# Graph attention layer: the last two row units move between the second block's masks and its scores

**Profile.** One profiled execution on the slowest core, in us unless ns is written; L12 is line 12 of the kernel. 1 busy time (PEld: TensorE's weight loads), 2 busy tenths in 40 slices (PEclk: granted clock), 3 DMA queues, 4 the chain that ended last, 5 costly groups with the idle time before them and its releaser, 6 DMA issues. The chain is left out here.

```text
span 1720.7 us, 46494 instructions
## 1 busy us (share of the span) xinstructions
PE 1593.7 (93%) x17016; PEld 492.6 (29%) x17016; DVE 1419.5 (82%) x4490; ACT 1297.3 (75%) x1425; POOL 1169.9 (68%) x1092
## 2 busy tenths in 40 slices
PE   6989999999999999999999999999999999999986
PEld 3422222323223232323323232232323232232313
DVE  6888989887998889887899879997898879998701
ACT  4547878788787878778787878778787877878783
POOL 4945487569856798558865789567874698567541
PEclk9879999999999999999999999999999999999998
DMA  7710046202460045400452035500462024500000
GB/s 211 184 50 2 2 134 123 69 2 61 130 129 15 2 117 131 84 2 26 147 109 53 2 97 130 106 2 12 136 127 59 2 63 140 105 2 2 8 1 13
DMA packets 174176, 119.85 MB, mean 70 GB/s; under 512 B 140238, under 2 KB 154447, under 8 KB 173948
## 3 DMA queue, kind: packets, MB, share of 16 engines
q1 hardware_dynamic: 163196, 108.49, 26.1%
q10 hardware_dynamic: 10752, 8.39, 1.7%
HBM read 77.25 MB, written 6.04 MB: 48 GB/s over the span
## 5 line engine op out<-in xcount | busy, mean ns | idle before, releaser
L817 DVE CUSTOM_DVE_ANT_0 masked_out<-ring_ps,row_mask 128x512 bf16<-128x512 f32 x2048 | 1312.6, 688 | 143.5 <-PE ring_ps L1039 102.4
L782 ACT ACTIVATE probs<-score_ps,score_scale 128x1024 f32<-128x1024 f32 x1024 | 1089.0, 1112 | 334.7 <-PE score_ps L1210 326.7
L564 POOL TENSOR_TENSOR probs<-probs,keep 128x1024 int32<-128x1024 int32 x256 | 605.0, 2364 | 281.4 <-ACT probs L782 269.9
L1103 PE MATMUL pv_ps<-probs,v_ones 128*17 128x512 f32 x4096 | 543.6, 598 | 4.4 <-POOL probs L564 3.3
L1039 PE MATMUL ring_ps<-k_stack,q_stack 51*64 51x512 f16 x4096 | 485.7, 397 | 15.1 <-DVE row_max L817 14.4
L1210 PE MATMUL score_ps<-q_stack,k_stack 51*64 51x512 f16 x4096 | 374.0, 391 | 19.7 <-ACT probs L782 0.3
L1195 PE MATMUL score_ps<-mask_t,ident_bf 64*64 64x512 bf16 x3072 | 281.3, 388 | 49.6 <-ACT probs L782 31.6
L1039 PEld LDWEIGHTS ring_ps<-k_stack,q_stack 51*64 51x64 f16 x4096 | 164.9, 104 | 493.1 <-DVE row_max L817 443.4
L1210 PEld LDWEIGHTS score_ps<-q_stack,k_stack 51*64 51x64 f16 x4096 | 117.3, 104 | 217.6 <-PE score_ps L1195 185.9
L817 DVE DVE_READ_ACCUMULATOR2_ANT row_max<- 128x1 f32 x2048 | 170.4, 83 | 0.0
L1195 PEld LDWEIGHTS score_ps<-mask_t,ident_bf 64*64 64x64 bf16 x3072 | 91.5, 105 | 211.2 <-ACT probs L782 163.0
(11 more groups left out here) (121 smaller groups left out, 811.7 us busy)
## 6 DMA issues: line engine op xcount, KB each, us to landing
adj_in<-adj SPq DMA_DIRECT2D x128, 512.0 KB, 4.2
q_stack<-q_dram SPq DMA_DIRECT2D x42, 64.0 KB
mask_t<-row_mask SPq DMA_TRANSPOSE x128, 3.4
xq<-xnT_dram ACTq DMA_DIRECT2D x8, 256.0 KB, 2.6
x_res<-x ACTq DMA_DIRECT2D x8, 256.0 KB, 4.5
out<-rows ACTq DMA_DIRECT2D x8, 256.0 KB, 2.5
xnT_dram<-attn ACTq DMA_DIRECT2D x4, 256.0 KB, 3.7
xnT_dram<-halves ACTq DMA_DIRECT2D x4, 256.0 KB, 2.1
```

Source lines behind the costliest of these rows:

```text
L564: nc.gpsimd.tensor_tensor(view, view, keep[:, KEPT.index(m), :].unsqueeze(1).broadcast_to([128, 2, TILE]), ALU.mult).then_inc(probs_masked, 1)
L782: nc.scalar.activation(probs[:, (2 * g + n) % SLOTS, :], score_ps[:, half:half + 2, :].rearrange("p a n -> p (a n)"), ACT.Exp, scale=score ...
L817: nc.vector.tensor_tensor_reduce(out=masked_out[:, place % 3, :], in0=ring_ps[:, place % 3, :], in1=row_mask[:, j, ch * 512:(ch + 1) * 512 ...
L1103: last = nc.tensor.matmul(pv_ps[32 * k:32 * k + HD + 1, :], v_ones[:, block_of(g, b), 2 * p + a, :], probs[:, (2 * g + b) % SLOTS, a * TIL ...
```

**Timings so far.**

| | before |
|---|---|
| median of three | 1720.45 us |
| profiled execution, its time | 1722.52 us |
| its span | 1720.7 us |
| TensorE busy | 1593.7 us, 93% |
| VectorE busy | 1419.5 us, 82% |
| ScalarE busy | 1297.3 us, 75% |
| GpSimd busy | 1169.9 us, 68% |
| exponentials' idle time before, released by scores | 326.7 us |
| row maxima's idle time before, released by row units | 102.4 us |

**Reference program.**

```python
def ref(x, adj, w_qkv, w_proj, b_proj, w1, b1, w2, b2, g1, be1, g2, be2):   # x 4096x128, adj 4096x4096
    qkv = (layer_norm(x, g1, be1) @ w_qkv).reshape(n, 3, 8, 16)
    q, k, v = qkv[:, 0], qkv[:, 1], qkv[:, 2]
    scores = einsum('nhd,mhd->hnm', q, k) * 16 ** -0.5
    scores = where(adj != 0, scores, -inf)
    attn = softmax(scores, axis=-1)
    x = x + einsum('hnm,mhd->nhd', attn, v).reshape(n, 128) @ w_proj + b_proj
    h2 = layer_norm(x, g2, be2)
    return x + gelu(h2 @ w1 + b1) @ w2 + b2
```

**Modification.** In a plain-block step the last two row units, which stood behind the second block's scores, now stand between that block's masks and its scores. Masked steps keep their order, and so do steps of an iteration without scores. Nothing is added or removed.

```diff
                 for g in range(STEPS):
-                    for x in range(UNITS // 2):
-                        row(g, x)
+                    row(g, 0)
+                    row(g, 1)
                     if c and pool_step(g):
+
                         scores(g, 0)
                         masks(g, 1)
+                        row(g, 2)
+                        row(g, 3)
                         scores(g, 1)
                     elif c:
                         masks(g, 0)
                         masks(g, 1)
                         scores(g, 0)
                         scores(g, 1)
-                    for x in range(UNITS // 2, UNITS):
-                        row(g, x)
+                        row(g, 2)
+                        row(g, 3)
+                    else:
+                        row(g, 2)
+                        row(g, 3)
```

**Estimate beforehand.** It took TensorE's own order plus round trips to ScalarE and VectorE as the bound; 0.09 us over 256 steps gives 23 us, partly hidden to about 14 us, so 1734 us, range 1704 to 1756.

**Outcome.** Change in run time: +1.0%.

The changed kernel takes 1738.46 us (median of four, 1737.97 to 1739.63), against 1720.95 us for the kernel before in the same session: 17.5 us more, a ratio of 1.0102 with a 95% interval of 1.0088 to 1.0115.

The account below looks back on a forecast made before the run.

Parts of the forecast that it names:

- a gap of about 0.24 us lay between masks and scores: Plain-block step, second block: TensorE issues nothing for about 0.48 us less 0.24 us of matmul issue, losing about 0.24 us.
- the two units would not fit into it: Moved row units, also 0.24 us: the fourth needs the first's bank from VectorE, about 861.23, so scores wait until 861.47.
- the round trip of 1.34 us: Masked step: from first rows at 862.68 to the last row unit's weight load, released by VectorE, at 864.02.
- each such step would grow by about 0.09 us: Plain-block steps: value products at 861.79 against 861.70; over 256 steps, 23 us in all before any hiding.
- a ScalarE fill hides part of it: Plain-block steps where a ScalarE fill follows: its own wait hides part of the 0.09 us growth; no separate size given.
- the average over 256 steps would be 0.05 to 0.06 us: All 256 plain-block steps (32 of 64 steps, eight tiles): estimated average growth 0.05 to 0.06 us, about 14 us in all.
- a later exponential of the second block would add to it: Second block of plain-block steps: its exponential on ScalarE comes later by 0.2 us or more, counting against the change.
- The way to a faster kernel: ScalarE frees mask banks later, fourth unit already free: 0.24 us saved in about half of 256, about 1690 us; faster: 0.27.

**Why the prediction was right, and where its terms were off.**

A plain-block step is one whose first block gets no mask on TensorE; a masked step has masks for both blocks. A ScalarE fill is a small extra job for ScalarE whose matmuls stand ahead of the value products in some steps.

**The main cause.** TensorE works its list in order, and the fourth row unit of a step needs a bank that VectorE frees only 1.34 us after the step's first unit was issued. Before, that wait ran beside the second block's scores; the change put the scores behind it. With only that wait added ahead of the scores, and no row unit moved, the kernel took 1740.1 us, against 1738.46 us for the change and 1721 us for the kernel before. With only the unit that doesn't wait moved, it took 1718.12 us. So the wait makes the loss, and the place of the row units does not.

**That a gap of about 0.24 us lay between masks and scores** was right. With VectorE's maxima halved, so that the bank was free in time, the changed order started the value products 1.76 us into a step instead of 1.98 us and took 1671.78 us against 1688.7 us. The gap was worth 1.0% there, with the units ready for it. The masks also started later in that pair, 0.94 us into the step instead of 0.77 us; in the 22 steps where they started before 0.60 us the changed order still lost 0.14 us each.

**That the two units would not fit into it** was right, by the round trip of 1.34 us read from the masked step behind it: in the step that the forecast worked out, the fourth unit's weights load 1.33 us after the first unit (865.83 to 867.16).

**That each such step would grow by about 0.09 us, from 1.81 to 1.90 us at the value products**, was right for that step: they start at 1.89 us (865.83 to 867.72), and the step grew from 2.79 to 2.87 us. As a size for all steps it was too small. The 139 plain-block steps with no ScalarE fill grew by 0.12 us on average (404.3 to 421.1 us together). Two things had been left out. In 31 steps the masks start under 0.60 us after the first unit, so the scores were done early, and the fourth unit waited for VectorE at 1.35 us before the change as well, with the value products at 1.69 us; now the four matmuls of the scores come between, and they start at 1.90 us, 0.22 us later. And in 49 of the 139 the fourth unit waits over 1.40 us, as in the step where VectorE first does a 0.18 us reduction and the unit starts at 1.51 us; those steps grew by 0.18 us on average. Where neither held and the masks started by 0.82 us, 31 steps grew by 0.10 us each, as forecast.

**That a ScalarE fill hides part of it** was right, and it hides nearly all: the 103 plain-block steps with such a fill before the value products grew by 0.8 us together. In 61 of them, where the fill is a small transposition of maxima, the value products start at a median of 1.93 us in both traces: the fill waits for the first block's exponential, which the change doesn't move.

**That the average over 256 steps would be 0.05 to 0.06 us, 14 us in all**, came out as 17.5 us. The count was off: the last 21 steps of the last tile have no row units, so 245 steps are changed, and 17.5 us are 0.071 us each. The nearness is partly luck: the average was an estimate that counted neither the steps with a fill nor those with early masks, and the misses work against each other, more loss than thought in 139 steps and almost none in 103.

**That a later exponential of the second block would add to it** did not show as time. The second block's scores did start 0.22 us later on average (1.24 to 1.46 us into a step with no fill), but the masked steps took 715.4 us against 715.7 us. In 29 of them the second masks started 0.27 us later and the step grew by 0.27 us; 40 others shrank by 0.20 us each.

**The way to a faster kernel**, that ScalarE frees the mask banks so late that the fourth unit is ready anyway, holds in part: in the 40 steps whose masks start after 0.82 us the change costs 0.01 us each, and 30 of them, with no extra VectorE work, get 0.05 us shorter. They were too few, and they gained a fifth of the 0.24 us: the masks start at 0.89 us in them, while a fourth unit that is free at 1.34 us needs no wait only behind masks that start at 1.10 us or later (1.34 less the 0.24 us that the masks take to issue). The 1690 us given for this way also lay outside the stated range of 1704 to 1756 us.

The strict order can also be read in the Trainium skill, page "TensorE: Matmul & The Clock Gate", section "The mechanism", which says that matmuls start and end in program order with no reordering. The trace agrees: in the changed kernel the scores' matmuls start at 867.18, right behind the held row unit, whose weights load at 867.16, though their masks were issued at 866.58, and 0.48 us had been enough for them in the kernel before.

**What to carry to other kernels.**

A gap in an in-order engine's list is filled only by work that is ready in it: before work is moved forward, take its last releaser and ask what the items behind it will wait for. With a ring of three banks and four units in a step, the fourth unit carries a round trip to the reader (here 0.58 us until the reader starts, 0.69 us for its work, 0.06 us back); keep it last, or shorten the reader's operation first. With the operation halved, and masks that came later, the same edit gained 1.0% instead of losing 1.0%. Read several steps, not one: the same edit cost 0.22, 0.14 or 0.01 us by where the masks stood.

**What the runs showed that had not been expected.**

- A held unit costs more than its wait. In plain-block steps with no fill the value products of the kernel before start 0.33 us after the mean start of the fourth unit (1.54 to 1.87 us); in the changed one 0.55 us (1.44 to 1.99 us), since the four matmuls of the scores come between. So the fourth unit started 0.10 us earlier on average, and the value products 0.12 us later.
- A unit that isn't held is free there: one unit between masks and scores left the 0.48 us between them as it was. Four matmuls of 64x64 weights and 512 columns start within 0.01 us of one another, and the next ones 0.24 us after them (866.58 to 866.82).
- VectorE is 81% busy and not the engine that the profile names as the limit, yet halving its row maxima took 1.9% off in the old order and, against the kernel before, 2.8% in the new one. In the old order the gain lies in the masked steps, where the fourth unit starts 1.31 us into the step instead of 1.45 us: 243 of them took 677.6 us instead of 715.7 us. The plain-block steps grew a little (from 2.86 to 2.92 us with no fill), as their masks wait longer for ScalarE. TensorE was bound in part by the latency of VectorE's answers, which its busy share doesn't show.
